# One program for attention and experts, logits begun in the attention's tail, dispatch weights turned by DMA

## The edit

The two blocks become one block "all". The attention's tiles become views of the experts' SBUF regions (`wv`, `wp` in `reg_h`, `w_out`, `v_win` in `reg_f`, `attn_cat` and `x2_b` in `reg_a`, and so on), so that both parts share one map with no barrier. The first loads of the slot embeddings, the casts of the expert weights, and the first fold are issued within the attention's slots; the logits of chunks 0 and 1 start with their first three blocks, and the fourth block follows once the last tiles are turned. The weights are turned by a DMA transpose on SyncE's queue instead of TensorE and VectorE. In the slots VectorE takes both `masked` first, then `add_x` and `second_norm`, then `phi_q` and `attended`; the output product waits for each half of its bank by itself; `b_a` has two banks from n = 24 on. The first half of `w1` is loaded in eight pieces during chunks 2 to 16.

```diff
-            with nc.Block("attn") as blk:
...
-        with nc.Block("moe") as blk:
+        with nc.Block("all") as blk:
...
+        wv, wp = reg_h[:, 0:8 * D], reg_h[:, 8 * D:16 * D]
+        w_out, v_win = reg_f[:, 0:8 * D], reg_f[:, 8 * D:16 * D]
+        attn_cat = reg_a[:, 0:H * CAT]
+        b_a = [bank[5], bank[2]]
+        def a_bank(n):
+            return n % 2 if n >= 24 else 0
...
 # SyncE, in the attention's slots
+                    if s == 12:
+                        e.wait_ge(ln_ok, NT)
+                        load_tok(0)
+                        load_tok(1)
+                    if s == 17:
+                        load_tok(2)
+                def to_tokens(i):
+                    q, s4 = i // 4, i % 4
+                    e.wait_ge(nrm_ok, i + 1)
...
+                    e.dma_start_transpose(
+                        a_tm[q % 2].rearrange("p (n s) -> p n s", s=512)
+                        [:, :, s4 * 128:(s4 + 1) * 128], a_sm[i % 2]).then_inc(tt_in[i % 2], 16)
                 for i in range(SC):
-                    e.wait_ge(l_cp, 4 * i + 4)
+                    e.wait_ge(l_cp, l_at(i, 3))
                     e.dma_start(dr["L_sp"][i], l_sb[i % 2]).then_inc(l_out[i % 2], 16)
                     if i + 3 < SC:
                         load_tok(i + 3)
+                    if i >= 1:
+                        to_tokens(i - 1)
...
 # GpSimd
+                def cast_experts(n):
+                    for c in (4096 * n, 4096 * n + 2048):
+                        if n < 4:
+                            e.dma_start(dr["w1_bf"][:, c:c + 2048],
+                                        dr["w1"][:, 16 * D + c:16 * D + c + 2048]
+                                        ).then_inc(w1_cv, 16)
+                        else:
+                            c -= 16 * D
+                            e.dma_start(dr["w2_bf"][:, c:c + 2048], dr["w2"][:, c:c + 2048]
+                                        ).then_inc(w2_cv, 16)
...
+                    if s in (14, 15):
+                        load_se(s - 14)
+                    if 8 <= s < 20:
+                        cast_experts(s - 8)
...
+                    if i % 2 == 0 and i <= 16:
+                        c = (i // 2 - 1) * 2048
+                        e.dma_start(reg_f[:, c:c + 2048], dr["w1"][:, c:c + 2048]
+                                    ).then_inc(w1_in[c // 8192], 16)
...
 # TensorE
+                for i in range(2):
+                    logits(i, (0, 1, 2))
+                for i in range(2):
+                    logits(i, (3,))
+                for i in range(2, SC):
+                    logits(i, (0, 1, 2, 3))
-                for i in range(SC):
-                    logits(i)
-                    if i >= 1:
-                        to_tokens(i - 1)
...
 # VectorE, a slot
+                    if 0 <= u < UNITS:
+                        masked(u, 0)
+                        masked(u, 1)
+                    if op_tile(s - 1) is not None:
+                        add_x(op_tile(s - 1))
+                    if op_tile(s - 2) is not None:
+                        second_norm(op_tile(s - 2))
+                    if 1 <= s < UNITS:
+                        phi_q(s)
+                    if 0 <= u < UNITS:
+                        attended(u, 0)
...
+                    if s == 17:
+                        fold_se(0)
...
-                    if i >= 1:
-                        ev_tokens(i - 1)
```

More of the change, by code:

```diff
@@ new lines, in build @@
+        x_ln = [rm_rep[:, i * D:(i + 1) * D] for i in range(2)]
+        tiny = sb("tiny", (128, 1), F32)
+        proj_bf = sb("proj_bf", (128, FT), BF16)
+        c_fm = sb("c_fm_s", (128, DJ), F32)
+        silu_bf = sb("silu_bf", (128, DJ), BF16)
+        sa_col = sb("sa_col", (128, DJ), F32)
+        oneca_col = sb("oneca_col", (128, DJ), F32)
+        st1 = sb("st1", (128, 12 * 2), F32)
+        mv1 = sb("mv1", (128, 2 * NT), F32)
+        rst1 = sb("rst1", (128, NT), F32)
+        nb1 = sb("nb1", (128, NT), F32)
@@ new lines, in build @@
+        sum2 = sb("sum2", (128, 2 * NT), F32)
+        ssq2 = sb("ssq2", (128, NT), F32)
+        mean2 = sb("mean2", (128, NT), F32)
+        msq2 = sb("msq2", (128, NT), F32)
+        rst2 = sb("rst2", (128, NT), F32)
+        ssn = sb("ssn", (128, NT), F32)
+        ga_rep = h2_b
+        b_out_row = x2_b[2]
+        wm_sa = v_win
+        wm_ca = reg_a[:, 0:8192]
+        wqk = [xn_tm[:, p * 4096:(p + 1) * 4096] for p in range(4)]
+        wm_half = [xn_tm[:, 0:8192], xn_tm[:, 8192:16384]]
@@ new lines, in build @@
+        b_q, b_k, b_t = bank[0], bank[1], bank[2]
+        b_s, b_z = bank[3], bank[4]
+        b_a = [bank[5], bank[2]]
+        b_o = [bank[6], bank[7]]
+        t_bf = b_t[:, 0:512].bitcast(BF16)
+        c_in = sem("c_in")
+        half_ok = sem("half_ok")
+        const_in = sem("const_in")
+        bout_in = sem("bout_in")
+        sa_in = sem("sa_in")
+        ca_in = sem("ca_in")
+        proj_in = sem("proj_in")
+        wv_in = sem("wv_in")
+        wqk_in = [sem("wqk_in%d" % i) for i in range(4)]
@@ new lines, in build @@
+        wout_in = sem("wout_in")
+        wm_in = [sem("wm_in%d" % i) for i in range(4)]
+        xl_in = [sem("xl_in%d" % i) for i in range(2)]
+        x2_ld = [sem("x2_ld%d" % i) for i in range(3)]
+        x2_st = [sem("x2_st%d" % i) for i in range(3)]
+        silu_ok = sem("silu_ok")
+        mv_mm = sem("mv_mm")
+        bn_ok = sem("bn_ok")
+        var1_ok = sem("var1_ok")
+        rst1_ok = sem("rst1_ok")
+        nb1_ok = sem("nb1_ok")
+        var2_ok = sem("var2_ok")
+        ms2_ok = sem("ms2_ok")
@@ new lines, in build @@
+        xl2_in = [sem("xl2_in%d" % i) for i in range(2)]
+        ln_ok = sem("ln_ok")
+        lt_mm = sem("lt_mm")
+        lt_ev = sem("lt_ev")
+        v_mm = sem("v_mm")
+        v_ev = sem("v_ev")
+        wp_mm = sem("wp_mm")
+        wp_ev = sem("wp_ev")
+        q_mm = sem("q_mm")
+        k_mm = sem("k_mm")
+        q_ex = sem("q_ex")
+        k_ex = sem("k_ex")
+        q_ok = sem("q_ok")
+        k_ok = sem("k_ok")
+        s_mm = sem("s_mm")
+        s_ok = sem("s_ok")
+        za_mm = sem("za_mm")
@@ new lines, in build @@
+        zs_mm = sem("zs_mm")
+        zs_cp = sem("zs_cp")
+        at_ok = sem("at_ok")
+        rep_mm = sem("rep_mm")
+        rep_ev = sem("rep_ev")
+        gab_ok = sem("gab_ok")
+        fold_ok = sem("fold_ok")
+        op_mm = sem("op_mm")
+        x2_ok = sem("x2_ok")
+        x2_sq = sem("x2_sq")
+        h2_ok = sem("h2_ok")
+        h2_sq = sem("h2_sq")
+        mean_ok = sem("mean_ok")
+        rst2_ok = sem("rst2_ok")
+        nrm2_ok = sem("nrm2_ok")
+        xn_ok = sem("xn_ok")
@@ new lines, in build, with op_tile, v_before, x_home @@
+        xt_in = [sem("xt_in%d" % i) for i in range(2)]
+        def op_tile(s):
+            return OP_SLOT.get(s)
+        def a_bank(n):
+            return n % 2 if n >= 24 else 0
+        def v_before(s):
+            return min(4 + s, 17)
+        def x_home(i):
+            return x2_b[i - 2] if i in (2, 3) else x_ln[i % 2]
+        def x_wait(e, i):
+            if i in (2, 3):
+                e.wait_ge(xl2_in[i - 2], 16)
+            else:
+                e.wait_ge(xl_in[i % 2], 16 * (i // 2 + (i < 2)))
@@ L840, in build @@
         sl = [reg_s[:, i * 4096:(i + 1) * 4096] for i in range(2)]
-        p_t = [bank[4 + i][:, 0:512].bitcast(BF16) for i in range(2)]
         def w1_at(hc, j):
@@ new lines, in _ @@
+                load_pieces(wm_ca, dr["wmod"][1], 8, ca_in)
+                e.wait_ge(half_ok, 1)
+                normalize(0)
+                normalize(1)
+                e.dma_start(proj_bf[:], dr["proj"][:]).then_inc(proj_in, 16)
+                load_qk(0)
+                load_pieces(wv, dr["wv"], 8, wv_in)
+                normalize(2)
+                normalize(3)
+                load_qk(1)
+                load_qk(2)
+                normalize(4)
+                normalize(5)
+                load_qk(3)
@@ L1060, in _, with mod_cols @@
             def _(e):
-                def logits(i):
-                    for nb in range(4):
-                        if i >= 1:
-                            e.wait_ge(l_cp, 4 * (i - 1) + nb + 1)
+                def mod_cols():
+                    for k, (src, got) in enumerate(((wm_sa, sa_in), (wm_ca, ca_in))):
+                        e.wait_ge(got, 16 * 8)
+                        for jo in range(DJ):
+                            for ji in range(DJ):
+                                mm = e.matmul(b_s[:, 8 * k + jo:8 * k + jo + 1],
+                                              src[:, ji * D + jo * 128:ji * D + (jo + 1) * 128],
+                                              silu_bf[:, ji:ji + 1],
+                                              start=(ji == 0), stop=(ji == DJ - 1))
+                    mm.then_inc(mv_mm, 1)
@@ new lines, in ln_transpose, with values @@
+                def ln_transpose(i):
+                    e.wait_ge(ln_ok, i + 1)
```

(258 more changed lines are left out.)

1077 lines of the change are left out of this document (339 added, 738 removed).

## The program it belongs to

```python
h = layernorm(x) * (1 + ca) + sa                  # sa..gb: six rows of silu(c) @ wmod
q, k, v = split(h @ w_qkv)                        # 8 heads of 128
q_phi, k_phi = elu(q @ proj) + 1, elu(k @ proj) + 1   # 64 features
s = q_phi . k_phi over a window of 7 tokens;  attn = s @ v_window / sum(s)
x = x + ga * (attn @ w_out + b_out)
h = layernorm(x) * (1 + cb) + sb
xn, se = rms_norm(h, gamma_x), rms_norm(slot_embeds, gamma_slot)   # 8 experts x 512 slots
logits = einsum('bsd,etd->bset', xn, se)
dispatch = softmax(logits, axis=1)                # over the tokens
slots = einsum('bsd,bset->betd', xn, dispatch)
processed = gelu(slots @ w1) @ w2                 # 1024 -> 4096 -> 1024
combine = softmax(logits over all 4096 slots)
x = x + gb * einsum(processed, combine)
```

## The kernel as it stood

| | |
|---|---|
| median of 3 runs (lowest, highest) | 2022.12 us (2021.97, 2045.69) |
| profiled execution: its time, its span | 2021.55 us, 2019.8 us |
| busy in the span: PE, DVE, ACT, POOL | 1858.7, 732.8, 571.9, 176.6 us |
| PE busy, granted clock, DMA share in 200 to 250 us | 44.75 of 50 us, 1.00, 0.28 |
| the same in 340 to 360 us | 12.59 of 20 us, 0.81, 0.32 |
| the same in 380 to 400 us | 0.00 of 20 us, 0.50, 0.53 |
| the same in 420 to 450 us | 14.57 of 30 us, 0.72, 0.94 |
| the same in 600 to 700 us | 100.00 of 100 us, 1.00, 0.96 |
| the same in 770 to 850 us | 80.00 of 80 us, 1.00, 0.30 |
| last DMA transposes of the attention issued | from 376.4 to 384.0 us |

### One profiled run, no edit

How to read it: one execution, slowest core, us unless ns; L and a number is a source line. 1 busy time by engine, 2 the same in 40 slices (tenths; PEclk the granted TensorE clock), 3 DMA queues, 4 the chain that set the end, 5 groups by cost and what they waited for, 6 DMA issues and landing times.

```text
span 2019.8 us, 24822 instructions; the slowest of 8 cores (2008.3 to 2019.8 us)
## 1 busy us (share of the span) xinstructions
PE 1858.7 (92%) x9376; PEld 865.5 (43%) x9376; DVE 732.8 (36%) x966; ACT 571.9 (28%) x840; POOL 176.6 (9%) x336
## 2 busy tenths in 40 slices
PE   1779888269999999999999999999999999999997
PEld 0434433034444444444444444444444444444443
DVE  1466755347555565510110000000001001169993
ACT  0344565335343344312030212112030302213320
POOL 4442111101111110000000000000000000000000
PEclk9999998689999999999999999999999999999999
DMA  9994233587799964332000000010100003268751
GB/s 178 180 183 97 76 110 114 126 201 196 165 187 200 190 187 134 132 141 93 26 17 16 27 11 32 6 37 2 41 1 16 26 17 130 104 181 252 237 184 63
DMA packets 90997, 218.04 MB, mean 108 GB/s; under 512 B 23041, under 2 KB 52097, under 8 KB 81282
## 3 DMA queue, kind: packets, MB, share of 16 engines
q1 hardware_dynamic: 70354, 149.31, 23.0%
q0 software_dynamic: 20528, 67.13, 18.4%
HBM read 194.42 MB, written 76.55 MB: 134 GB/s over the span
## 4 chain that ended last, share of the span: by engine, by line
PE 75%; DMA 3%; DVE 1%; issue 0%; ACT 0%; SPq 0%; DVEq 0%; POOL 0%; ACTq 0%; POOLq 0%
PE bank L1111 22%; PE bank L1132 22%; PE bank L1092 11%; PE bank L1069 11%; PE bank L1169 9%; DMA rm_rep<-slot_embeds 1%; PE bank L1081 1%; DMA xn_tm<-L_sp 1%; DVE m_run L1284 1%; DMA reg_h<-se_t 1%; PE bank L1150 0%; SPq L994 0%; PE bank L1179 0%; DVE xn_tm L1277 0%; ACT reg_h L1370 0%
## 5 line engine op out<-in xcount | busy, mean ns | idle before, releaser
L1401 ACT ACTIVATE reg_h<-bank 128x512 bf16<-128x512 f32 x256 | 152.7, 597 | 706.5 <-PE bank L1111 706.5
L1269 DVE TENSOR_TENSOR reg_e<-bank,gb_rep 128x512 bf16<-128x512 f32 x56 | 36.1, 686 | 690.3 <-PE bank L1132 690.3
L1069 PE MATMUL bank<-hx,reg_h 128*128 128x512 bf16 x1024 | 230.7, 384 | 44.2 <-DVE reg_h L1220 29.7
L1132 PE MATMUL bank<-reg_a,reg_h 128*128 128x512 bf16 x1024 | 226.2, 379 | 0.0
L1132 PE MATMUL bank<-xn_tm,reg_h 128*128 128x512 bf16 x1024 | 226.2, 379 | 0.0
L1092 PE MATMUL bank<-reg_a,xn_tm 128*128 128x512 bf16 x1024 | 225.7, 379 | 0.5 <-DVE reg_s L1258 0.5
L1111 PE MATMUL bank<-reg_s,reg_f 128*128 128x512 bf16 x1024 | 222.6, 379 | 0.2 <-DVE reg_s L1258 0.2
L1111 PE MATMUL bank<-reg_s,hx 128*128 128x512 bf16 x1024 | 222.5, 379 | 0.0
L1069 PEld LDWEIGHTS bank<-hx,reg_h 128*128 128x128 bf16 x1024 | 101.0, 99 | 167.9 <-issue 50.9
L1111 PEld LDWEIGHTS bank<-reg_s,hx 128*128 128x128 bf16 x1024 | 100.0, 98 | 121.3 <-issue 0.6
L1132 PEld LDWEIGHTS bank<-xn_tm,reg_h 128*128 128x128 bf16 x1024 | 100.2, 98 | 120.8
(11 more groups left out here) (147 smaller groups left out, 1663.4 us busy)
## 6 DMA issues: line engine op xcount, KB each, us to landing
L_sp<-reg_h SPq DMA_DIRECT2D x32, 1024.0 KB, 6.5
xn_tm<-L_sp SPq DMA_DIRECT2D x20, 1024.0 KB, 14.2
rm_rep<-slot_embeds SPq DMA_DIRECT2D x32, 512.0 KB, 8.3
w_bf<-w POOLq DMA_DIRECT2D x12, 1024.0 KB, 11.8
x_b<-x SPq DMA_DIRECT2D x18, 512.0 KB, 4.1
xn_tm<-wmod POOLq DMA_DIRECT2D x32, 256.0 KB, 13.8
x_sp<-x_b SPq DMA_DIRECT2D x16, 512.0 KB, 2.8
reg_h<-se_t POOLq DMA_DIRECT2D x8, 1024.0 KB, 10.7
```

Of the source, the lines that this page charges most:

```text
L1069: mm = e.matmul(bank[nb][:, 0:512], se_g[(i // 4) % 2][:, c:c + 128], hx[:, j * HS + nb * 512:j * HS + (nb + 1) * 512], start=(j == 0), st ...
L1132: mm = e.matmul(bank[4 + 2 * (t % 2) + half][:, 0:512], reg_h[:, hc * 512 + st * 128:hc * 512 + (st + 1) * 128], w2_at(hc, half), start=(h ...
L1401: e.activation(reg_h[:, hc * 512:(hc + 1) * 512], bank[u % 4][:, 0:512], AF.Gelu).then_inc(h_act, 1)
```

## Forecast, written ahead of the run

It took the kernel as bound by TensorE standing still at the seam, then by TensorE fully busy from 443 to beyond 851 us. 48 + 27 - 6 = 69 us off 2022 gave about 1953 us, range 1922 to 1988.

## Timing with the edit

The kernel now needs 2.0% more time.

The changed kernel takes 1.0204 times as long as before (95% interval 1.0148 to 1.0261): 2059 to 2068 us against 2022. (Its median over four runs, 2142.66 us, holds two runs in which a whole die ran at a lower clock; they are left out here and in all that follows, medians and ratios alike.) The forecast was 1953 us. The profiled execution took 2058.82 us, its span is 2057.3 us.

The account below looks back on a forecast made before the run.

Parts of the forecast that it names:

- The seam: Where the two blocks meet: chunks 0 and 1 finish near 391 us, where chunk 2 began at 443; 48 us off.
- the second bank and the split waits: In the attention: a second bank and split waits give back some of 11.2 us of waiting.
- The chunks: Expert chunk steps: without TensorE's transposes 0.89 us go from each of 30 steps; 27 us off.
- The attention: Attention slots: gains from bank and split waits against later phi_q and attended and casts filling DMA; 6 us lost in all.
- The named way to a slower kernel: DMA transposes share SyncE's queue with logits' stores; steps stretch to 17 us, ending about 2040 us; chance of slower 0.04.

## Afterwards

### Why the prediction was wrong

The prediction had 1953 us, 69 us less than before; the kernel became 2.04%, about 41 us, slower. The main cause is two terms of some 40 us each in the attention, which the forecast had put at 6 us together, a small gain taken off. VectorE's new order in the slots costs 2.0%: with the old order alone put back the kernel takes 1.0002 of the time before, against 1.0204. The casts of the expert weights (the rewriting as bf16 in DRAM on GpSimd's queue) cost 1.9% where they were moved to, the attention's slots: 1.0008 with them there and 0.9816 with them in the chunks, both with VectorE's old order and with the weights turned by TensorE. So the casts eat all that the merge of the two blocks gains, and the turns by DMA on top, forecast as 27 us off, give nothing: 1.0002.

1. The seam, forecast as 48 us off: the mechanism was right, the size some 10 us too large. With the merge alone (old order, casts in the chunks, turns by TensorE) chunk 2 started at 396.5 us instead of 443.0 and the last dispatch ended 39.8 us earlier; the time fell by 38 us. Some 6 us of that come from the attention, whose last product ended at 366.6 us instead of 372.8; the prediction had hoped for something there from the second bank and the split waits, which no run takes apart. This is a gain that the kernel as changed never shows, because the attention's last product ends at 427.5 us in it.

2. The chunks, forecast as 27 us off for the turns: the step did shrink from 14.7 to 13.8 us, but the time did not. The step of the argument that failed is the estimate that a turn takes 6 us in a step of 13.8 and so is hidden: it took a landing time from a stage in which the DMA engines were about a third busy (0.28 and 0.32 in the table of before) into one where they are full (1.12 from 450 to 500 us). At the start of the chunks, beside the logits' stores, the slot embeddings and the pieces of `w1`, the first turned tile took 23.1 us and the fourth 21.8 us in the chain of waits. Between the attention's last product and the first dispatch the kernel with turns by DMA needed 81.0 us, that with turns by TensorE 63.6 (both with casts in the slots and VectorE's old order), and in what follows it won back about as much: 1.0002 against 1.0008. With the casts in the chunks the turns by DMA cost 4.1%, some 83 us (1.0227 against 0.9816), and TensorE waited 73.4 us for turned tiles.

3. The attention, forecast as 6 us lost: this term was mis-sized most of all, though both of its causes were named. That `attended` and `phi_q` come later in each slot was seen, but not followed to TensorE: the one bank of weighted values waits for `attended`, up to 5.4 us in a slot, and tile 6 starts 29 us late. Of these some 18 us are longer waits, and some 12 us the granted clock, which stood at 0.87 up to there instead of 1.00; in the end the order cost 2.0%. The casts were seen to fill the DMA engines, but the price was put on the wrong transfer, VectorE's wait for the first slot embeddings, of which the trace shows none in the tail (behind it TensorE waited 12.8 us for folded embeddings). What stood in the way were the attention's own transfers, the loads of `x` and the stores of `x2`: a store must land before its buffer can be loaded again in the next slot, and it took up to 42.7 us instead of 2.8 while GpSimd's queue held 81% of the engines' time. With the casts in the slots and nothing else different, the attention's last product came 42 us later (408.7 against 366.6 us).

4. The named way to a slower kernel was close in its time (2040 us; with the 6 us lost its own terms give 2049) and half right in its cause: the DMA transposes do contend, but the step, once it ran, was 13.8 us and not 17; the stall comes at the start of the stage, and the larger losses lie in the attention. That its time came near is luck. A chance of 0.04 for a slower kernel was far too low: the casts and the turns were each judged alone, against landing times of a kernel in which only one of the two stages was full.

What stays open: the casts and the turns were put back, not made cheaper, so it wasn't tried whether casts spread over more of the attention would fit. The stall from 340 to 360 us is no accident of one profile: the three other kernels with casts in the slots have a stall of the same kind, with stores of 38.3 to 39.7 us in their chains of waits, and the kernels with casts in the chunks have none. Why the order costs 40 us beside turns by DMA and some 30 beside turns by TensorE (1.0160 against 1.0008) is seen only as longer waits at the start of the chunks, and was not tested by itself.

### What to carry to other kernels

Before moving transfers into a stage, add up the DMA share that they had where they were and the share of the stage that takes them in; two moves that each fit can be too much together. Work that fills the DMA engines does not only delay itself: look for small stores and loads in the receiving stage whose landing frees a buffer. And in an in-order engine's queue, an operation that frees a single PSUM bank belongs ahead of work that nothing waits for soon.

### What the hardware showed that was not expected

The DMA turn of 128x2048 bf16 is dear in engine time. From 770 to 850 us, with seven turns, the DMA share is 0.72, and before it was 0.30; the changed kernel has more loads in that window too, so not all of the difference is the turns. Before, 8.90 MB of stores and loads took 29.8% of the engines there; in the changed kernel the same queue took 63.8% for 12.93 MB, 3.67 MB of it turned. At the rate of before the other 9.26 MB take 31%, which leaves an estimated 3.7 us of all 16 engines for each turn, some 140 GB/s. Its median landing time of 8.1 us for 512 KB, beside the other traffic, is about 65 GB/s, and its issue held SyncE's queue for 5.3 us at 556 us of the span and for 19.8 us at 503 us, so that later stores waited behind it. The Trainium skill's page "DMA: Bandwidth & Descriptors", section "Latency and other measured facts", gives 261 GB/s for DMA transposes with a non-contiguous middle dimension; the trace of this kernel does not reach that, and the measurement decides. No run here times a turn with the DMA engines otherwise idle.

Two queues did not share the engines evenly: from 320 to 366 us 81.2% went to the packets of GpSimd's queue (casts and two loads of slot embeddings), of 3.6 KB in the mean (5.04 MB in 1390), and 17.4% to the other queue's, of 0.65 KB (1.57 MB in 2400). In the kernel with old order and turns by TensorE only casts were issued on GpSimd's queue from 297 to 337 us, and it held 82.3%. The same page of the Trainium skill, section "Queues, rings and completion order", says that an engine goes round its queues by whole packets; the trace agrees so far as the queue with the larger packets gets the larger share, though no run here takes the two apart.

The granted clock followed the stalls, and so a wait cost more than its length. It was 0.50 (the lower of TensorE's two levels, 1.2 GHz) from 340 to 360 us, where TensorE did nothing, 0.67 to 0.81 in the 60 us behind it, and 0.74 to 0.79 in mid-stage where the kernel with casts and DMA turns in the chunks waited. In the slots, where VectorE's new order made TensorE wait 4.6 to 5.4 us at a time, the 16 matmuls behind the wait took 5.4 to 5.9 us; behind a wait of 0.9 us in the same trace they took 3.6 us.
